# A new order of TensorE's, VectorE's and ScalarE's work in the steps of a recommender kernel, and a last tile with split spreading copies and sums ahead of the gram products

### What is the reference?

```python
B, F, V, E, D1, DD, L2 = (2048, 32, 6250, 64, 256, 16, 128)   # B as drawn: r_sparse is (2048, 32)
emb = tables[jnp.arange(F)[None, :], sparse]          # (B, F, E), rows of 32 tables
Lz = jnp.einsum('bfe,dfe->bd', emb, Wz) + bz
inner = jnp.einsum('bie,bje->bij', emb, emb)          # gram matrix of the fields
Lp_inner = jnp.einsum('bij,dij->bd', inner, Wpi) + bpi
s = emb.sum(axis=1)
outer = s[:, :, None] * s[:, None, :]
Lp_outer = jnp.einsum('bij,dij->bd', outer, Wpo) + bpo
L1 = Lz + Lp_inner + Lp_outer + B1
h = jnp.tanh(jnp.concatenate([L1, dense], axis=1) @ W1 + b1)
h = jnp.tanh(h @ W2 + b2)
out = (h @ W3 + b3)[:, 0]
```

### Which lines change?

In all steps but the last, the third group of gram products moves ahead of `layer1` and the fourth ahead of the second stretch of the linear contraction; TensorE's first transposes stay behind that stretch. The two hot fetches go on either side of the third quarter's transposes, and VectorE picks the first hot field, takes in the third quarter, and then picks the second. VectorE takes in the first quarter after all four gram moves. ScalarE moves the third and fourth groups ahead of `tanh1` and `tanh2`. In the last tile VectorE makes two of the four spreading copies of the last quarter, the small layers of tile 14 go behind the last transposes and among the gram products of tile 15, and the sums of tile 15 go ahead of its gram products.

```diff
@@ -153,6 +153,7 @@
         transposed = sem("transposed")
         lin_ready = sem("lin_ready")
         spread = sem("spread")
+        last_spread = sem("last_spread")
         part_ready = sem("part_ready")
         half_ready = sem("half_ready")
         s_summed = sem("s_summed")
@@ -260,6 +261,8 @@
             def grams(t, parity, g):
                 if g == 0:
                     pe.wait_ge(spread, quarter(t, NQ - 1))
+                    if isinstance(t, int) and t == NT - 1:
+                        pe.wait_ge(last_spread, 1)
                     pe.wait_ge(hot_in_emb, HOT_LAST if isinstance(t, int) and t == NT - 1 else (t + 1) * NH)
                 if not (isinstance(t, int) and t == 0 and g < 2):
                     pe.wait_ge(gram_lo_moved, quarter(t, g - 2))
@@ -347,36 +350,32 @@
                 if not first:
                     turn_l1(x)
                 contract_linear(b, before, 0, 6)
+                grams(b, before, 2)
                 if not first:
                     layer1(x)
+                grams(b, before, 3)
                 contract_linear(b, before, 6, 10)
                 transposes(t, parity, use, 0)
                 if not first:
                     layer2(x)
-                grams(b, before, 2)
                 contract_linear(b, before, 10, 14)
                 if not first:
                     layer3(x)
-                grams(b, before, 3)
                 contract_linear(b, before, 14, FH)
                 transposes(t, parity, use, 1)
                 grams_moved(b)
                 if not last:
                     spread_quotients(t + 1)
                 contract_inner(b)
-                if not last:
-                    for n in range(NH):
-                        fetch_hot(t + 1, n)
-                transposes(t, parity, use, 2)
                 if last:
+                    transposes(t, parity, use, 2)
                     contract_outer(b)
                     turn_l1(b)
-                    layer1(b)
                     contract_linear(t, parity, 0, KQ)
-                    layer2(b)
-                    contract_linear(t, parity, KQ, 2 * KQ)
-                    layer3(b)
-                    contract_linear(t, parity, 2 * KQ, 3 * KQ)
+                else:
+                    fetch_hot(t + 1, 0)
+                    transposes(t, parity, use, 2)
+                    fetch_hot(t + 1, 1)
                 transposes(t, parity, use, 3)
 
             pe.wait_ge(id_loaded, 2 * DMA_INC)
@@ -397,11 +396,16 @@
             step(NT - 2, 0, NT // 2)
             step(NT - 1, 1, NT // 2, last=True)
             t, parity = NT - 1, 1
+            layer1(t - 1)
+            contract_linear(t, parity, KQ, 2 * KQ)
+            sum_halves(t)
+            grams(t, parity, 0)
+            grams(t, parity, 1)
+            layer2(t - 1)
+            contract_linear(t, parity, 2 * KQ, 3 * KQ)
+            layer3(t - 1)
+            grams(t, parity, 2)
             contract_linear(t, parity, 3 * KQ, FH)
-            grams(t, parity, 0)
-            sum_halves(t)
-            grams(t, parity, 1)
-            grams(t, parity, 2)
             grams(t, parity, 3)
             grams_moved(t)
             contract_inner(t)
@@ -419,6 +423,14 @@
                     dst = gram[r * F:(r + 1) * F].rearrange(
                         "p j (h i q) -> p q h i j", h=2, q=SPC)[:, q, :, g * GQ:(g + 1) * GQ]
                     last = copy(dst, src)
+            return last
+
+        def spread_fields(copy, parity, j, halves):
+            for g in halves:
+                for h in range(2):
+                    src = linT[h * E:(h + 1) * E, parity, j * KQ:(j + 1) * KQ, g * HB:(g + 1) * HB]
+                    f0 = j * CQ + h * KQ
+                    last = copy(xg[g * E:(g + 1) * E, parity, :, f0:f0 + KQ], src.rearrange("p k b -> p b k"))
             return last
 
         def gram_moves_may_start(engine, t, g):
@@ -521,6 +533,10 @@
                 nc.vector.tensor_copy(linT[:, parity, ks, :], ps_t[:]).then_inc(lin_ready, 1)
 
             def quarter_sum(t, parity, j):
+                if isinstance(t, int) and t == NT - 1 and j == NQ - 1:
+                    dve.wait_ge(lin_ready, quarter(t, j))
+                    spread_fields(nc.vector.tensor_copy, parity, j, (1,)).then_inc(last_spread, 1)
+                    dve.wait_ge(last_spread, 1)
                 dve.wait_ge(spread, quarter(t, j))
                 nc.vector.reduce_sum(s_part[:, j, :], xg[:, parity, :, j * CQ:(j + 1) * CQ],
                                      AX_X).then_inc(part_ready, 1)
@@ -564,23 +580,25 @@
                 if not first:
                     bias_l1(x)
                 gram_lo(b, 1)
-                quarter_in(t, parity, 0)
                 gram_lo(b, 2)
                 gram_lo(b, 3)
+                quarter_in(t, parity, 0)
                 form_pairs(b)
                 quarter_in(t, parity, 1)
                 if not last:
                     mark_hot(t + 1)
                 quarter_sum(t, parity, 0)
                 quarter_sum(t, parity, 1)
-                if not last:
-                    for n in range(NH):
-                        pick_hot(t + 1, 1 - parity, n)
-                quarter_in(t, parity, 2)
                 if last:
+                    quarter_in(t, parity, 2)
                     copy_l1(b)
+                    quarter_sum(t, parity, 2)
                     bias_l1(b)
-                quarter_sum(t, parity, 2)
+                else:
+                    pick_hot(t + 1, 1 - parity, 0)
+                    quarter_in(t, parity, 2)
+                    pick_hot(t + 1, 1 - parity, 1)
+                    quarter_sum(t, parity, 2)
                 quarter_in(t, parity, 3)
                 quarter_sum(t, parity, 3)
 
@@ -627,13 +645,8 @@
 
             def spread_quarter(t, parity, j):
                 act.wait_ge(lin_ready, quarter(t, j))
-                for g in range(2):
-                    for h in range(2):
-                        src = linT[h * E:(h + 1) * E, parity, j * KQ:(j + 1) * KQ, g * HB:(g + 1) * HB]
-                        f0 = j * CQ + h * KQ
-                        last = nc.scalar.copy(xg[g * E:(g + 1) * E, parity, :, f0:f0 + KQ],
-                                              src.rearrange("p k b -> p b k"))
-                last.then_inc(spread, 1)
+                halves = (0,) if isinstance(t, int) and t == NT - 1 and j == NQ - 1 else (0, 1)
+                spread_fields(nc.scalar.copy, parity, j, halves).then_inc(spread, 1)
 
             def halve_hot(n):
                 act.wait_ge(hot_loaded, NH * DMA_INC)
@@ -671,25 +684,20 @@
                 nc.scalar.activation(y_sb[:, bass.ds(t * TB, TB)], ps_y, ACT.Identity,
                                      bias=b3_sb[:, 0:1]).then_inc(y_ready, 1)
 
-            def step(t, parity, first=False, last=False):
+            def step(t, parity, first=False):
                 b, x = t - 1, t - 2
                 sums_to_sbuf(b)
                 gram_hi(b, 0)
                 gram_hi(b, 1)
+                gram_hi(b, 2)
                 if not first:
                     tanh1(x)
+                gram_hi(b, 3)
+                if not first:
                     tanh2(x)
-                gram_hi(b, 2)
-                if not first:
                     store_y(x)
-                gram_hi(b, 3)
-                for j in range(NQ - 1):
+                for j in range(NQ):
                     spread_quarter(t, parity, j)
-                if last:
-                    tanh1(b)
-                    tanh2(b)
-                    store_y(b)
-                spread_quarter(t, parity, NQ - 1)
 
             act.wait_ge(id_loaded, 2 * DMA_INC)
             nc.scalar.activation(tanh_warm[:], id_sb[:, 0:1], ACT.Tanh).then_inc(y_ready, 1)
@@ -713,11 +721,16 @@
                 step(u * 2 + 2, 0)
                 step(u * 2 + 3, 1)
             step(NT - 2, 0)
-            step(NT - 1, 1, last=True)
+            step(NT - 1, 1)
             t = NT - 1
+            tanh1(t - 1)
             sums_to_sbuf(t)
-            for g in range(NQ):
-                gram_hi(t, g)
+            gram_hi(t, 0)
+            tanh2(t - 1)
+            gram_hi(t, 1)
+            store_y(t - 1)
+            gram_hi(t, 2)
+            gram_hi(t, 3)
             tanh1(t)
             tanh2(t)
             store_y(t)
```

### What does the profiler show before the change?

The page is one execution under the profiler, slowest core; times in us unless marked ns, Lnnn a source line. Parts: engine busy times, 40 slices in busy tenths (PEclk is TensorE's granted clock), DMA queues, the critical chain, the costliest instruction groups (busy, mean ns, idle before and its releaser), DMA issues.

```text
span 733.0 us, 10481 instructions
## 1 busy us (share of the span) xinstructions
PE 607.5 (83%) x3666; PEld 461.3 (63%) x3666; DVE 390.1 (53%) x896; ACT 354.2 (48%) x900; POOL 455.5 (62%) x486
## 2 busy tenths in 40 slices
PE   0103598989899998989898998989898998989967
PEld 0001476767586776767685867767585867767755
DVE  2354573746646564645656474746556475646170
ACT  0565362645445553635454554636444555636360
POOL 5777777777777777777777677576757677000000
PEclk9999799999999999999999999999999999999978
DMA  8943363636363453636363543636363543303030
GB/s 269 396 52 27 30 86 26 91 27 90 26 84 32 42 73 30 86 27 89 26 90 26 59 52 29 80 27 85 26 83 26 65 44 32 63 5 60 0 63 1
DMA packets 54825, 46.29 MB, mean 63 GB/s; under 512 B 9555, under 2 KB 46307, under 8 KB 54019
## 3 DMA queue, kind: packets, MB, share of 16 engines
q0 software_dynamic: 15424, 15.83, 26.6%
q1 hardware_dynamic: 39380, 30.21, 18.6%
HBM read 44.94 MB, written 1.06 MB: 63 GB/s over the span
## 4 chain that ended last, share of the span: by engine, by line
PE 77%; DVE 10%; ACT 6%; issue 4%; DMA 1%; POOL 1%; DVEq 0%; SPq 0%
PE ps_l L293 18%; PE ps_g L315 17%; PE ps_l L278 13%; PE ps_g L271 9%; PE ps_l L286 8%; DVE gram L421 4%; PE ps_mlp L325 3%; PE ps_t L249 3%; PE ps_mlp L322 2%; DVE linT L521 2%; ACT xg L634 2%; PE ps_s L256 1%; PE ps_g L307 1%; DVE picked L509 1%; DVE ps_g L465 1%
## 5 line engine op out<-in xcount | busy, mean ns | idle before, releaser
L233 POOL DMA_INDIRECT emb<-tables,raw x482 | 455.2, 944 | 168.9 <-issue 143.2
L634 ACT COPY xg<-linT 64x256 f32<-64x256 f32 x256 | 162.6, 635 | 180.1 <-DVE linT L521 177.5
L421 DVE COPY gram<-ps_g 32x64 f32<-32x64 f32 x512 | 138.0, 270 | 55.9 <-PE ps_g L271 49.0
L421 ACT COPY gram<-ps_g 32x64 f32<-32x64 f32 x512 | 139.3, 272 | 42.1 <-PE ps_g L271 35.6
L293 PE MATMUL ps_l<-wpo_sb,rot_pairs 128*128 128x256 f32 (+1 forms) x544 | 134.6, 407 | 0.0
L315 PE MATMUL ps_g<-hot_tab,one_hot 128*128 128x448 bf16 x630 | 123.4, 356 | 6.1 <-DVE one_hot L500 6.1
L278 PE MATMUL ps_l<-wz_sb,linT 128*128 128x256 f32 x512 | 125.2, 388 | 0.8 <-DVE linT L521 0.8
L293 PEld LDWEIGHTS ps_l<-wpo_sb,rot_pairs 128*128 128x128 f32 (+1 forms) x544 | 108.9, 205 | 21.3 <-issue 5.3
L249 PE MATMUL ps_t<-id_sb,emb 128*128 128x128 f32 x256 | 42.0, 290 | 84.8 <-DVE linT L521 55.5
L315 PEld LDWEIGHTS ps_g<-hot_tab,one_hot 128*128 128x128 bf16 x630 | 61.7, 99 | 65.0 <-DVE one_hot L500 8.9
L278 PEld LDWEIGHTS ps_l<-wz_sb,linT 128*128 128x128 f32 x512 | 92.9, 191 | 15.3 <-DVE linT L521 1.0
(11 more groups left out here) (50 smaller groups left out, 274.7 us busy)
## 6 DMA issues: line engine op xcount, KB each, us to landing
rot_pairs<-s_scratch SPq DMA_DIRECT2D x16, 544.0 KB
rot_pairs<-s_scratch SPq DMA_DIRECT2D x16, 512.0 KB
emb<-tables,raw POOLq DMA_INDIRECT x482, 3.4
hot_raw<-hot_t SPq DMA_DIRECT2D x2, 1568.0 KB, 10.6
wpo_sb<-wpo_a SPq DMA_DIRECT2D x1, 2176.0 KB, 26.0
rot_pairs<-wpo_b SPq DMA_DIRECT2D x1, 2176.0 KB, 31.6
wz_sb<-wz_t SPq DMA_DIRECT2D x1, 2048.0 KB, 18.0
wpi_sb<-wpi_t SPq DMA_DIRECT2D x1, 1024.0 KB, 20.6
```

What stands on the lines that cost most here:

```text
L233: nc.gpsimd.indirect_dma_start(out=emb[:, parity, c, :], out_offset=None, in_=rows, in_offset=bass.IndirectOffsetOnAxis(ap=row_of[:, t * F ...
L421: last = copy(dst, src)
L634: last = nc.scalar.copy(xg[g * E:(g + 1) * E, parity, :, f0:f0 + KQ], src.rearrange("p k b -> p b k"))
```

### What were the times without the change?

| what | value |
|---|---|
| median of 3 runs | 732.95 us (732.27 to 733.64) |
| the profiled execution's own time | 734.79 us |
| span of the profile | 733.0 us, mean granted TensorE clock 0.966 |
| busy share: PE, PEld, VectorE, ScalarE, GpSimd | 83%, 63%, 53%, 48%, 62% |
| chain that ended last, by engine | PE 77%, DVE 10%, ACT 6%, issue 4% |

### What did the forecast say?

TensorE was taken to bound the kernel, busy 83% of the span; 733 us less 42 for waits, 8 for the clock and 8 at the end gave 675 us. Predicted 676 us, range 667 to 689.

### Did it help?

The edit saved 8.9% of the run time.

The changed kernel takes 667.41 us (median of 4 runs, 666.71 to 670.02) against 732.76 us before in the same comparison: ratio 0.911, 95% interval 0.909 to 0.914, or 65 us less. The profiled execution took 667.28 us, with a span of 665.1 us and a mean granted clock of 0.992 (0.966 before).

What follows compares the result with a forecast made beforehand.

Steps and rivals of the forecast that it cites:

- The two stops: TensorE in steady steps: 1.9 us for VectorE's third-quarter copy, about 1.1 us before the quotients; both on the chain, both to go.
- The waits: TensorE's idle time in the steady steps: 3.0 us less in each of 14 steps, 42 us.
- The clock: Outer contraction behind the 1.9 us wait, 8.92 or 7.53 us in alternate steps: less idling returns 8 us over the run.
- The end: Last tile: earlier transposes, gram moves and sums, halved spread; last inner contraction starts about 8 us sooner.
- My strongest objection: VectorE's tail after the second pick misses the sums by over 3 us a step; 4 us gives about 747 us; slower 0.03.
- GpSimd's floor: Gathers take 37.4 us a tile against a 36.7 us step, but start about 35 us ahead, lose 10, do not bind.

### Why was the prediction right, and where its terms were off?

**The two stops were the cause, and both went.** I predicted that TensorE's waits of 1.9 us for the third quarter's copy and 1.1 us for the emptied gram tile lie on the chain in every step, and that the new order hides both. In the new kernel no wait of PE is left in 13 steps; PE is busy for 36.43 of 36.43 us. With the split hot fetches alone the kernel took 695.1 us against 733.7, with the earlier gram products alone 718.2 us. In the traces of these two the 13 full steps are 40.0 and 17.0 us shorter, together 57.0, and with both parts they are 57.1 us shorter: the parts add up with nothing given back.

**The waits were counted right, the restarts were left out.** A clean step shrank from 39.9 to 36.43 us, by 3.5 us, not 3.0. The other 0.5 us is TensorE's restart after the two stops, a term that my sum put at nothing: the four products for the quotients took 0.71 us behind a stop and 0.45 us without one, the four transposes 0.66 and 0.44. Over 13 steps this is 6.6 us that my 42 us did not hold.

**The clock gave more than I put in.** I saw the outer contraction take 8.92 us in one step and 7.53 us in the next, took the two clocks to alternate, and allowed 8 us for it. They do not alternate: of the 13 full steps 7 took 41.6 us at a mean granted clock of 0.96, the other 6 took 39.9 us at 1.00, that is, all at the upper of the two levels, 2.4 GHz; the part of a long step at the lower one, 1.2 GHz, cost 1.7 us, 12 us in all, and lay in the four transposes (0.95 against 0.66 us) and the outer contraction (8.92 against 7.53 us) right behind the 1.9 us stop. The cause is that stop: with four useless products put into it, and the wait for VectorE ending where it did, all 13 steps ran at 1.00 and took 11.5 us less, with more work to do (725.2 us against 733.7 for the kernel). The short stop left alone (1.1 us a step) cost nothing of this kind, the long one left alone (1.9 us) kept 7 steps with a stretch at the low clock. Why only about every second of these stops does it is open. The Trainium skill, "TensorE: Matmul & The Clock Gate", section "A second HAM failure mode: psum-queue depth-cycling", describes a like pattern in another kernel: a TensorE that idles briefly between groups of matmuls, often enough, swings between the half and the full clock and loses throughput between bursts. The traces agree, 0.96 against 1.00 over a step, for the stops of 1.9 us but not for those of 1.1 us. The first step, 4.7 us shorter, was in my sum with no more than 3 us; its mean clock was 0.92 before and 0.94 after, and with the same new order in three traces it took 35.2 to 36.7 us.

**The end: 8 us predicted, 9.8 us measured.** I predicted that the last inner contraction starts about 8 us sooner, and it does: 46.2 us after tile 14's sums instead of 54.2. The rest is clock again, which I had left out here: that contraction took 5.27 us before and 3.69 us after, the same 16 instructions, and a small layer behind it 0.3 us less. With the last tile's part alone (728.2 us against 733.7), the stretch from tile 14's sums to the end fell by 6.9 us; the new gram order adds 1.15 us ahead of the last sums, and the clock of the inner contraction, 5.18 us with that part alone, 1.5 us. This gift is fragile. When ScalarE made all four spreading copies in the changed kernel (one execution), the sums came 1.0 us later, as expected of the two further copies, and the end 3.0 us later, since the inner contraction went back to 5.27 us. TensorE's wait right ahead of it was 2.4 us in both, so what decided is open. The sums ahead of the gram products are worth 1.1 us, by one execution with the two exchanged: not because the sums go through DRAM to the outer contraction, as I thought (it did not wait there), but because ScalarE's gram moves start earlier, 1.4 us by the two traces.

**What could have turned it.** My strongest objection was VectorE's chain behind the second fetch, put at 7.1 us against the 8.0 us of TensorE's work that have to cover it. In the new kernel it ended at 525.08 us, and TensorE took the sums at 526.10 us: 1.0 us to spare. GpSimd's floor did not bind either, although a step of 36.4 us is now quicker than the 37.4 us that 30 gathers take: the last gather was issued at 606.0 us and the last rows were wanted at 629.3 us.

**The sum.** Predicted 676 us with 667 to 689; measured 667.4 us, just inside. Summed: the 13 steps gave 57.1 us (waits 38.5, restarts 6.6, clock 12.0), the first 4.7, the end 9.8, and the time ahead of the first sums took back 3.7 us, which is within what three traces with the new order differ there (86.1 to 90.2 us). I had 42 us for the waits of 14 steps, the first among them, 8 for the clock and 8 for the end. The direction and the mechanism were right; the terms that were mis-sized are the restarts, put at nothing and worth 6.6 us in 13 steps, and the clock, put at 8 us and worth 12.0 us in the steps and some 2 us at the end. Both were too low, and the time came out only 0.4 us above the lower bound.

### What carries over to other kernels?

A stop of the busiest engine costs more than the row of waits says: here 38.5 us of waits in 13 steps were worth 57.1 us, because each stop had a restart and the longer one in about half of the steps also dropped the clock for what came next. Look in the windows for steps of two lengths with the same instruction count and different granted clocks; if they are there, price the low clock by the difference of the two lengths and ask which stop precedes it. When an engine has two jobs ahead of a third that the busiest engine waits for (here VectorE, both picks ahead of the copy of the third quarter), put the third between them, and on the busiest engine put work behind which it can end.

### What did the runs show of the hardware that I had not expected?

- A stop of 1.9 us of TensorE per step of about 40 us lowers the clock in 7 of 13 steps (in each of three traces: the kernel before, with the gram order alone, with the last tile's part alone); with 0.2 us of stop left or with a stop of 1.1 us, in none. Other executions of the kernel before had mean clocks from 0.966 to 0.974, so they may have had fewer long steps.
- The length of the stop does not settle it alone: a wait of 2.4 us ahead of the last inner contraction was followed by 3.69 us for its 16 instructions in the changed kernel and by 5.27 us with the split undone.
- Keeping TensorE at work on results that nobody reads made the kernel faster: ratio 0.989 (0.984 to 0.993).
- Time ahead of the first sums varied from 86.1 to 90.2 us between profiled executions with the same work there, so a single span is good to a few us only, and differences are better read between two events inside the trace.
